# Row attention over 32 images: the softmax product moves from GpSimd to VectorE and takes the scale 2^14 with it

**Profiler page.** How to read it: one execution, slowest core, us unless ns; L and a number is a source line. 1 busy time by engine, 2 the same in 40 slices (tenths; PEclk the granted TensorE clock), 3 DMA queues, 4 the chain that set the end, 5 groups by cost and what they waited for, 6 DMA issues and landing times.

```text
span 258.5 us, 11476 instructions
## 1 busy us (share of the span) xinstructions
PE 230.7 (89%) x4553; PEld 192.9 (75%) x4553; DVE 207.2 (80%) x472; ACT 204.3 (79%) x355; POOL 215.4 (83%) x364
## 2 busy tenths in 40 slices
PE   2267888999999999999999999999999999989883
PEld 2054556788888788888878888888888888868772
DVE  0263888999998889988988989987889888986790
ACT  1035797889998898999988899888899989897543
POOL 7015698799999988999988999998899999998572
PEclk9999999999999999999999999999999999999998
DMA  6900003534356455655665455656565654333555
GB/s 242 345 12 0 3 4 75 135 80 108 115 166 205 132 163 181 182 185 181 185 176 153 140 146 150 181 186 182 180 180 185 182 148 148 104 103 108 181 207 207
DMA packets 42629, 38.43 MB, mean 149 GB/s; under 512 B 34000, under 2 KB 34384, under 8 KB 42576
## 3 DMA queue, kind: packets, MB, share of 16 engines
q1 hardware_dynamic: 41856, 37.50, 47.2%
q10 hardware_dynamic: 720, 0.20, 0.3%
HBM read 16.97 MB, written 16.78 MB: 131 GB/s over the span
## 4 chain that ended last, share of the span: by engine, by line
PE 76%; DVE 6%; DMA 6%; issue 4%; POOL 3%; SPq 1%; ACTq 1%; ACT 1%; DVEq 0%; POOLq 0%
PE xT_ps L443 9%; PE vr_ps L537 9%; PE s_ps L500 8%; PE to_ps L521 6%; PE to_ps L469 6%; PE to_ps L472 5%; PE to_ps L523 5%; PE to_ps L522 5%; PE vr_ps L487 5%; PE vr_ps L489 5%; PE vr_ps L488 5%; PE to_ps L470 5%; DMA b_in<-in_L_conv_bv 3%; PE stat_ps L453 3%; DMA probT<-packed 3%
## 5 line engine op out<-in xcount | busy, mean ns | idle before, releaser
L273 POOL TENSOR_TENSOR X_lo<-X,X_hi 128x512 f16<-128x512 f32 x64 | 74.1, 1158 | 2.1 <-ACT X_hi L356 2.1
L604 DVE BATCH_NORM_STATS2 records<-xT_ps 128x6 f32<-128x512 f32 x64 | 44.3, 694 | 19.3 <-PE xT_ps L443 17.1
L373 ACT ACTIVATE V_hi<-vr_ps 128x512 f16<-128x512 f32 x64 | 38.8, 606 | 19.8 <-PE vr_ps L489 19.5
L307 POOL TENSOR_SCALAR resT<-u,o_scale,mean_var 128x512 f32<-128x512 f32 x64 | 50.1, 783 | 4.6 <-DVE u L695 1.8
L695 DVE SCALAR_TENSOR_TENSOR u<-to_ps,o_shift,X 128x512 f32<-128x512 f32 x64 | 46.7, 733 | 3.7 <-PE to_ps L523 3.7
L364 ACT ACTIVATE t<-to_ps,h_col,t_scale 128x512 f32<-128x512 f32 x64 | 49.1, 775 | 0.0
L521 PE MATMUL to_ps<-probT,V_hi 128*128 128x128 f16 x256 | 47.1, 220 | 2.2 <-DMA probT<-packed 1.8
L522 PE MATMUL to_ps<-probT,V_hi 128*128 128x128 f16 x256 | 46.6, 218 | 0.0
L523 PE MATMUL to_ps<-probT,V_lo 128*128 128x128 f16 x256 | 46.5, 218 | 0.0
L489 PE MATMUL vr_ps<-w_hi,X_lo 128*128 128x128 f16 x256 | 46.1, 219 | 0.0
L488 PE MATMUL vr_ps<-w_lo,X_hi 128*128 128x128 f16 x256 | 46.1, 219 | 0.0
(11 more groups left out here) (75 smaller groups left out, 486.9 us busy)
## 6 DMA issues: line engine op xcount, KB each, us to landing
x_tok<-in_x SPq DMA_DIRECT2D x32, 512.0 KB, 4.5
out_x<-res SPq DMA_DIRECT2D x32, 512.0 KB, 3.2
probT<-packed SPq DMA_DIRECT2D x120, 32.0 KB, 2.4
w_in<-in_L_conv_wq ACTq DMA_DIRECT2D x1, 64.0 KB, 4.4
w_in<-in_L_conv_wk ACTq DMA_DIRECT2D x1, 64.0 KB, 5.4
w_in<-in_L_conv_wv ACTq DMA_DIRECT2D x1, 64.0 KB, 6.6
b_in<-in_L_conv_bk ACTq DMA_DIRECT2D x1, 0.5 KB, 7.7
b_in<-in_L_conv_bv ACTq DMA_DIRECT2D x1, 0.5 KB, 9.0
```

What stands on the lines that cost most here:

```text
L273: nc.gpsimd.tensor_tensor(X_lo[:, n % HB, half(h)], X[:, n % XB, half(h)], X_hi[:, n % HB, half(h)], ALU.subtract).then_inc(Xlo_ready, 1)
L307: nc.gpsimd.tensor_scalar(by_row[:, rows], u[:, n % UB, half(h)].rearrange("p (h j q) -> p h j q", j=TILES, h=ROWS // 2), o_scale[:], mean ...
```

**Timings so far.**

- time, median of 3 runs (lowest to highest): 261.43 us (260.47 to 262.38)
- profiled execution: its own time, its span: 260.24 us, 258.5 us
- TensorE (PE) busy; granted clock: 230.7 us, 89%; 0.997 of full speed
- VectorE (DVE) busy: 207.2 us, 80%
- ScalarE (ACT) busy: 204.3 us, 79%
- GpSimd (POOL) busy: 215.4 us, 83%
- chain that ended last, by engine: PE 76%; DVE 6%; DMA 6%; issue 4%; POOL 3%

**Computes.**

```python
def _L0_conv_ref(x, wq, bq, wk, bk, wv, bv):          # B, H, W, C = 32, 32, 32, 128
    q = jnp.einsum('bhwc,cf->bhwf', x, wq) + bq
    k = jnp.einsum('bhwc,cf->bhwf', x, wk) + bk
    v = jnp.einsum('bhwc,cf->bhwf', x, wv) + bv
    attn = jnp.einsum('bhwc,bhvc->bhwv', k, q)        # within one row of 32 pixels
    attn = jax.nn.softmax(attn, axis=-1)
    out = jnp.einsum('bhwv,bhvc->bhwc', attn, v)
    return out * x
...
x = x + _L0_conv_ref(_gn(x), ...)                     # _gn: group norm, 32 groups, eps 1e-5
```

**Patch.** GpSimd's scaling of the row sums and its product are removed, with one tile and one semaphore. VectorE takes the reciprocal of the row sums themselves, and a new VectorE instruction, in the order between the second half of the moments and `spread`, computes `(E * 2^14) * rinv`, over 128 x 256 float32 with `rinv` broadcast over 32 elements. The scaled probabilities that come out are the same quantity as before.

```diff
@@ GpSimd
-            def sum_scaled(n):
-                pool.wait_ge(rsum_done, done(n))
-                nc.gpsimd.tensor_scalar(rsum_ps[:, n % SB], rsum[:, n % SB], 1.0 / PS, None,
-                                        ALU.mult).then_inc(rsumps_done, 1)
-            def probabilities(n):
-                pool.wait_ge(rinv_done, done(n))
-                nc.gpsimd.tensor_tensor(
-                    prob[:, n % SB], E[:, n % SB],
-                    rinv[:, n % SB].rearrange("p (n o) -> p n o", o=1).broadcast_to([P, TILES, ROW]),
-                    ALU.mult).then_inc(prob_ready, 1)
...
                 p_low(i - 1)
-                sum_scaled(i)
                 result(i - 3, 0)
-                probabilities(i)
                 result(i - 3, 1)
@@ VectorE
             def inverse(n):
-                dve.wait_ge(rsumps_done, done(n))
-                nc.vector.reciprocal(rinv[:, n % SB], rsum_ps[:, n % SB]).then_inc(rinv_done, 1)
+                dve.wait_ge(rsum_done, done(n))
+                nc.vector.reciprocal(rinv[:, n % SB], rsum[:, n % SB]).then_inc(rinv_done, 1)
+            def probabilities(n):
+                dve.wait_ge(rinv_done, done(n))
+                nc.vector.scalar_tensor_tensor(
+                    prob[:, n % SB], E[:, n % SB], PS,
+                    rinv[:, n % SB].rearrange("p (n o) -> p n o", o=1).broadcast_to([P, TILES, ROW]),
+                    ALU.mult, ALU.mult).then_inc(prob_ready, 1)
...
                 inverse(i - 1)
                 moments(i + 2, 1)
+                probabilities(i - 1)
                 spread_out(i + 2)
```

More of the change, by code:

```diff
@@ L127, in row_attention_kernel @@
         rsum = sb("rsum", [P, SB, TILES])
-        rsum_ps = sb("rsum_ps", [P, SB, TILES])
         rinv = sb("rinv", [P, SB, TILES])
@@ L165, in row_attention_kernel @@
         s_ready, smax_done, centred_done = sem("s_ready"), sem("smax_done"), sem("centred_done")
-        E_ready, rsum_done, rsumps_done, rinv_done = (
-            sem("E_ready"), sem("rsum_done"), sem("rsumps_done"), sem("rinv_done"))
+        E_ready, rsum_done, rinv_done = sem("E_ready"), sem("rsum_done"), sem("rinv_done")
         prob_ready, Phi_ready, Plo_ready, PT_ready = (
@@ L274, in x_low @@
                                         X_hi[:, n % HB, half(h)], ALU.subtract).then_inc(Xlo_ready, 1)
-            def sum_scaled(n):
-                if not real(n):
-                    return
-                pool.wait_ge(rsum_done, done(n))
-                nc.gpsimd.tensor_scalar(rsum_ps[:, n % SB], rsum[:, n % SB], 1.0 / PS, None,
-                                        ALU.mult).then_inc(rsumps_done, 1)
-            def probabilities(n):
-                if not real(n):
-                    return
-                pool.wait_ge(rinv_done, done(n))
-                nc.gpsimd.tensor_tensor(
-                    prob[:, n % SB], E[:, n % SB],
-                    rinv[:, n % SB].rearrange("p (n o) -> p n o", o=1).broadcast_to([P, TILES, ROW]),
-                    ALU.mult).then_inc(prob_ready, 1)
             def p_low(n):
@@ L666, in inverse @@
                     return
-                dve.wait_ge(rsumps_done, done(n))
-                nc.vector.reciprocal(rinv[:, n % SB], rsum_ps[:, n % SB]).then_inc(rinv_done, 1)
+                dve.wait_ge(rsum_done, done(n))
+                nc.vector.reciprocal(rinv[:, n % SB], rsum[:, n % SB]).then_inc(rinv_done, 1)
+            def probabilities(n):
+                if not real(n):
+                    return
+                dve.wait_ge(rinv_done, done(n))
[3 more added lines that the diff above has]
+                    ALU.mult, ALU.mult).then_inc(prob_ready, 1)
             def transpose_p(n):
```

**Estimate beforehand.** The prediction took TensorE to bound the kernel, with a step of 6.88 us. A loss of 0 to 3 us and some 1 to 3 us back at the pipeline's ends about cancel: 261.0 us, range 257.5 to 264.5 us.

**Effect.** The edit cost 9.1% of the run time.

The kernel after took 284.79 us (median of 4 runs, 283.75 to 285.21), against 260.95 us before (259.45 to 262.38): the ratio is 1.091, with a 95% interval of 1.084 to 1.098. The change made the kernel 9% slower, by 24 us.

A forecast was written before the change was run, and what follows sets the result against it.

The forecast's parts named there:

- TensorE bounds the kernel, and it has under 0.1 us to spare ahead of the statistics: TensorE, at 76% of the chain, sets the pace; under 0.1 us is left between its last product and the statistics.
- The new product takes 0.4 us on VectorE and moves `spread` by 0.25 to 0.3 us: VectorE, ahead of `spread`: the new instruction takes 0.4 us, hides its first 0.1 us, and delays `spread` by 0.25 to 0.3 us.
- The spread ends near 156.86 us, so TensorE is held by 0 to 0.1 us per image: `spread` ends near 156.86 us, the statistics start at 156.89 us; TensorE loses 0 to 3 us over 32 images.
- Most of GpSimd's relief lies off the path: GpSimd loses 0.85 us of work per image but has 3% of the chain, so most of this gains no time.
- The ends of the pipeline give 1 to 3 us back, and this cancels the loss: At the pipeline's ends two GpSimd hops and its rare holds vanish, some 1 to 3 us back, about cancelling 0 to 3 us lost.
- The strongest way to the slower side: a product of 0.5 us or more: VectorE's new instruction makes `spread` 0.2 us late per image, giving about 267 us; slower by over 1% had chance 0.22.

**Why the prediction was wrong.**

The prediction was 261.0 us, within 257.5 to 264.5 us, no real change; the kernel took 284.79 us.

**The main cause.** VectorE's `spread`, which spreads the image moments and which TensorE's statistics wait for, went from 0.21 to about 1.17 us, because it now meets GpSimd's `X_lo` (1.16 us), which makes the low part of the image, and the two operations do not run at once while `spread` has both its inputs in SBUF, where the kernel's tiles lie. TensorE, which sets the pace, waits for it: 0.95 us per image ahead of its weight loads and 0.78 us ahead of its matmuls (12.3 and 10.1 us over 13 images). A step grew from 6.88 to 7.80 us. With all instructions of a step and their order kept and only the small operands of `spread` and of the new product moved to PSUM, where TensorE's results go, so that neither reads two inputs from SBUF, the kernel took 261.52 us beside 260.67 us before, and `spread` 0.20 us while `X_lo` ran over it. With `X_lo` instead made to wait for `spread`, it took 263.93 us.

Before the change `X_lo` came too late to meet `spread` (156.38 to 156.59 us). GpSimd in the kernel before:

```profile
156.25 0.81 POOL L307 TENSOR_SCALAR resT<-u,o_scale,mean_var 128x512 f32<-128x512 f32 x1
157.03 1.16 POOL L273 TENSOR_TENSOR X_lo<-X,X_hi 128x512 f16<-128x512 f32 x1
```

The Trainium skill states this rule ("SBUF — State Buffer", section "SBUF: two separate sides"): VectorE and GpSimd share a port pair that a VectorE operation with two SBUF inputs and a GpSimd operation that reads SBUF take in turns, and the one that comes second waits out the whole instruction. The trace agrees: where `X_lo` came first, `spread` ended 0.08 us after it (158.37 and 158.29 us). No run here separates GpSimd's reads from its writes.

**Step by step.**

- *TensorE bounds the kernel, and it has under 0.1 us to spare ahead of the statistics.* Right, and it is why the clash costs nearly its full length. `spread` now ends 2.11 us after the second half of the moments starts, 1.16 us more than before. It had been done 0.30 us before TensorE's turn to the statistics (156.59 and 156.89 us); that part was free, and a step is longer by 0.92 us.
- *The new product takes 0.4 us on VectorE and moves `spread` by 0.25 to 0.3 us.* The length was right (0.41 us). The shift was smaller: `spread` starts 157.20 - 156.26 = 0.94 us after the second half of the moments, 0.20 us more than the 0.74 us of before.
- *The spread ends near 156.86 us, so TensorE is held by 0 to 0.1 us per image.* This step failed. It added the shift to a length of 0.21 us that was taken as fixed. The length depends on what GpSimd does at that moment, and 0 to 3 us for the whole kernel became some 24 us.
- *Most of GpSimd's relief lies off the path.* As a gain, yes: without the clash the change is worth nothing (261.52 beside 260.67 us). But the relief was not neutral. It let `X_lo` start as soon as ScalarE's input was there, and so onto `spread`; before, GpSimd's full list had kept the two 0.44 us apart (`spread` ended at 156.59, `X_lo` started at 157.03 us). With the product added on VectorE and GpSimd's list left as it was, the kernel took 267.16 us; with GpSimd's two operations left out and nothing added, 263.75 us in one run. Neither part alone gives 24 us.
- *The ends of the pipeline give 1 to 3 us back, and this cancels the loss.* The traces, one of each kernel, show no such gain. From the last `spread` to the end 32.0 us passed before, and about 32.5 us both in the kernel after and with `X_lo` made to wait. Only with GpSimd's two operations left out and nothing put in their place was it less, 31.0 us. Nor was there a loss to cancel: with `X_lo` made to wait, or the small operands in PSUM, no wait of TensorE for `spread` is listed between 100 and 200 us. So without the clash the sum comes out right with both its terms near nothing, which is in part luck.
- *The strongest way to the slower side: a product of 0.5 us or more.* The wrong rival. The product was on time, and the operation behind it was late.

The trace of the kernel before showed the clash already, and the prediction made no use of it. In its timeline (VectorE, then GpSimd), while the pipeline fills:

```profile
26.41 0.62 DVE L610 TENSOR_TENSOR spread<-records,member 128x48 f32<-128x48 f32 x1
...
50.99 0.41 DVE L610 TENSOR_TENSOR spread<-records,member 128x48 f32<-128x48 f32 x1
```

```profile
25.82 1.15 POOL L273 TENSOR_TENSOR X_lo<-X,X_hi 128x512 f16<-128x512 f32 x1 [1.74 <-ACT X_hi L356]
...
50.72 0.62 POOL L287 TENSOR_TENSOR prob<-E,rinv 128x256 f32<-128x256 f32 x1
```

An operation that takes 0.21 us in nearly every image took 0.62 and 0.41 us in these two, and ended 0.06 us after GpSimd's operation each time (27.03 against 26.97 us, 51.40 against 51.34 us). From these rows the price could have been had, as an estimate: a `spread` that starts just behind an `X_lo` of 1.16 us is held for nearly 1 us beyond its own 0.21 us, the 0.30 us that it had to spare are nearly taken up by the forecast shift of 0.25 to 0.3 us, and 32 images make up to about 30 us on the slower side.

**What to carry to other kernels.**

Before work is moved between VectorE and GpSimd, look for VectorE operations with two SBUF inputs near the path, and for the GpSimd operation that will run beside them once its list is shorter: a relieved engine starts its next work earlier, and here that work stretched a 0.21 us operation to 1.17 us in nearly every image. An operation of one shape with more than one length in a trace (0.21, 0.41, 0.62 us) is the sign to follow to the other engine's timeline. If the clash can't be ordered away, a small second operand can be put into PSUM; here that alone took the kernel from 284.79 to 261.52 us.

**What was not expected of the hardware.**

- GpSimd is held too, but the records hide part of it. In the kernel after, `X_lo` overlapped the product ahead of it by 0.14, 0.24, 0.32 and 0.42 us in four images (149.34, 157.04, 53.99 and 94.31 us), and was longer than its 1.16 us by 0.00, 0.09, 0.17 and 0.27 us: each time some 0.15 us less than the overlap. So the two operations do not exclude each other from the recorded start of `X_lo` on. That is read from these rows; no run tests it.
- Who is first decides, by about a tenth of a microsecond. With GpSimd's two operations left out, an `X_lo` that started 0.13 us ahead of `spread` held it for 1.09 us in all, while one that started 0.02 us behind it left it at 0.21 us.
- GpSimd's scaling of the result, `resT`, which has one tensor input, holds VectorE as well. With the product added on VectorE alone, it took 0.86 or 0.87 us in three images at the end of the run, where it started 0.17 to 0.18 us behind `resT`, and ended 0.27 to 0.28 us after it, much as behind `X_lo` (0.27 us); in the kernel after, one that started 0.20 us behind `resT` took 0.84 us (256.90 us). Yet in the kernel before `spread` ran in 0.21 us in nearly every image, 0.13 us behind the start of `resT` (156.38 and 156.25 us). There it was `resT` that was longer, 0.81 us where others took 0.77 us, as if `spread` had come first; no run tests that.
